# The first of each token's two expert rows is loaded and added earlier in a mixture-of-experts kernel

## The chip, the core and the metric

The kernel runs on one core of one Trainium2 chip. The metric is the device time of one execution in microseconds (us). Before the change it is 726.69 us, the median of 3 runs (726.49 to 727.76). The engines are TensorE (PE), VectorE (DVE), ScalarE (ACT), GpSimd (POOL) and SyncE (SP); SP and POOL also issue the DMAs here.

## The reference

One layer on 4 x 512 tokens of 256 numbers, all in float32: a Mamba-2 mixer (input projection, convolution, chunked scan, gate, output projection) and then a mixture of experts, each with a residual. Only the second half matters for the change:

```
logits = xt @ w_router.T                      # 2048 tokens, 8 experts
topk_w, topk_i = top_k(sigmoid(logits), 2)    # two experts for each token
topk_w = topk_w / sum(topk_w)
out  = sum over the two experts e of topk_w[e] * wd[e] @ (silu(wg[e] @ x) * (wu[e] @ x))
out += the same without a weight for two shared experts
x = x + out
```

With the inputs that the reference draws, the eight experts get 820, 850, 754, 566, 494, 258, 206 and 148 token rows.

## The kernel before

**Slots.** A slot is a tile of 128 rows that one expert works on. The rows are sorted by expert, and each expert's rows are rounded up to whole slots; there is room for `SLOTS` = 39 (numbers 0 to 38), and slots that no expert needs run as slots of the last expert. `ends[:, 1, e]` is the number of slots up to and with expert e. It is computed on the device in `count_tiles`, and `name_places` (line 1164) makes integers of such numbers for the engines to read.

**The routed loop.** For each slot POOL gathers the token rows into `xs` (line 503, two buffers), PE turns them, multiplies by the gate and up weights, turns the result and multiplies by the down weights. ACT and DVE split every operand into a high and a low part in between. The result of a slot goes from a PSUM bank to `ry` by ACT (`result`, line 766), and POOL scatters it by an indirect DMA to `chosen_y` in device memory (`send`, line 505; semaphore `ry_saved`, 16 for each send). There is one `ry`: ACT waits in `result(n)` until all sends before have landed. `chosen_y` has two parts of 2048 rows, one for each token's first chosen expert by number (k = 0, the lower one) and one for its second (k = 1), and behind them rows for slots' empty places.

**The order on ACT and PE** in a slot n: three silu pieces, the turned input of n + 1, the result of slot n - 1, the turned hidden rows of n. PE computes gate and up of slot n before the down product of slot n - 1. So a late result delays only what ACT has behind it.

**Weights.** Four places in `ring` hold experts' weights. SP loads experts 4 to 7 into places that came free (`load_split`, line 372): it waits until the last slot of expert e - 4 is computed. Expert 7 has place 3; expert 6 has place 0.

**The end.** `picked`, the buffer for the rows that come back, takes the memory of place 0 and the start of place 1. When all 39 sends have landed (`sp_.wait_ge(ry_saved, 16 * SLOTS)`), SP issues 16 loads of 256 KB: 8 groups of 2 token tiles, and for each group k = 0 and k = 1, on one semaphore for each group. Then the rows are weighed and added to `res`, 16 token tiles for each k. Eleven of the 16 tiles are DVE's, with one `scalar_tensor_tensor` (row times weight plus `res`) for each k; five (tiles 2, 5, 8, 11, 14) are shared between ACT, which weighs the row, and POOL, which adds it. The order is by tile, and within a tile k = 0 and k = 1. SP stores each group (256 KB, 8 stores) when its adds are done.

Of the kernel before, what the change touches and what calls it, by code (L numbers as in the profile page):

```python
# [8 lines left out]
ALU = mybir.AluOpType  # L9
# [3 lines left out]
P = 128  # L13
BATCH, SEQ, DM = 4, 512, 256
TILES = BATCH * SEQ // P
# [15 lines left out]
TOPK = 2  # L31
# [13 lines left out]
def program(nc, u_in, w_in_d, conv_d, head_d, norm_d, w_out_d, router_d, experts_d, out_d):  # L45
    with ExitStack() as ctx:
# [139 lines left out]
        need_f = rb("need_f", [P, SLOTS])  # L186
        need_i = rb("need_i", [P, SLOTS], mybir.dt.int32)
        free_i = rb("free_i", [P, NE - PLACES], mybir.dt.int32)
        slot_p = rb("slot_p", [P, TOPK, TILES], mybir.dt.uint32)
        slot_t = rb("slot_t", [P, TOPK, TILES], mybir.dt.uint32)  # L190
        row_of = rb("row_of", [P, TOPK, TILES])
# [34 lines left out]
        def part(j, i):  # L226
# [30 lines left out]
        part_saved = [[sem(f"part_saved{w}_{i}") for i in range(4)] for w in range(2)]  # L257
        GROUPS = 8
        POOL_ADDS = 3
        weighed, pool_added = sem("weighed"), sem("pool_added")  # L260
        counts_used, rows_filled, rows_sent, rows_ready, row_step = (
            sem(n) for n in ("counts_used", "rows_filled", "rows_sent", "rows_ready", "row_step"))
        picked_loaded = [sem(f"picked_loaded{i}") for i in range(GROUPS)]
        stage_loaded = [sem(f"stage_loaded{i}") for i in range(NSH)]
        wh_ready, wl_ready, gate_ps, up_ps, gate_ready, prod_ready, hh_ready, hl_ready, down_step, added, stored = (
# [41 lines left out]
        @block.sync  # L307
        def _(sp_):
            sp_.dma_start(res[:, 0:CH, :], res_dram(u_in)[:, 0:CH, :]).then_inc(u0_loaded, 16)
            sp_.dma_start(w_in_s[:], w_in_d).then_inc(w_in_loaded, 16)  # L310
            sp_.dma_start(conv_s[:], conv_d).then_inc(small_loaded, 16)
            sp_.dma_start(head_s[:], head_d).then_inc(small_loaded, 16)
            sp_.dma_start(norm_s[:], norm_d).then_inc(small_loaded, 16)
            sp_.dma_start(router_s[:], router_d).then_inc(small_loaded, 16)
            sp_.dma_start(w_out_s[:], w_out_d).then_inc(w_out_loaded, 16)
            sp_.dma_start(res[:, CH:, :], res_dram(u_in)[:, CH:, :]).then_inc(u_loaded, 16)
            sp_.wait_ge(win_split, 4)
            sp_.wait_ge(wout_split, 2)
            sp_.dma_start(stage[0][:], experts_d[NE]).then_inc(stage_loaded[0], 16)

            with sp_.Fori(0, BATCH) as b:
                for c in range(CH):
                    sp_.wait_ge(xn2_ready, b * CH + c + 1)
                    sp_.dma_start(xn2_d[bass.ds((b * CH + c) * P, P), :], xn2[:, c % 2, :]).then_inc(xn2_saved[c % 2], 16)

            sp_.wait_ge(x2l_ready, TILES)
            sp_.wait_ge(lg_ready, TILES)
            for i in range(2):
                sp_.wait_ge(xn2_saved[i], 16 * TILES // 2)

            def load_whole(j):

                sp_.dma_start(whole[PAIR[j]][:], experts_d[ORDER[j]]).then_inc(whole_loaded[PAIR[j]], 16)

            def save(j, first, end):
                for i in range(first, end):
                    at = slice(i * PART, (i + 1) * PART)
                    sp_.wait_ge(part_low, 4 * j + i + 1)
                    sp_.dma_start(split_d[ORDER[j]][:, :, at], ring[:, PAIR[j], :, at].bitcast(F32)).then_inc(part_saved[PAIR[j] // 2][i], 16)

            def saved(j):
                for i in range(4):
                    sp_.wait_ge(part_saved[PAIR[j] // 2][i], 16 * (j // 2 + 1))

            sp_.dma_start(stage[1][:], experts_d[NE + 1]).then_inc(stage_loaded[1], 16)
            load_whole(0)
            sp_.wait_ge(numbers_ready, 5)
            sp_.dma_start(slot_row.rearrange("(p s) o -> p (s o)", p=P), no_row[:]).then_inc(rows_filled, 16)
            sp_.wait_ge(wl_ready, NSH * PIECES)
            load_whole(1)  # L350
            save(0, 0, 4)
            save(1, 0, 2)
            saved(0)
            load_whole(2)
            save(1, 2, 4)
            saved(1)
            load_whole(3)
            sp_.wait_ge(down_step, CH * IT)
            load_whole(4)
            sp_.wait_ge(rows_sent, 16 * TOPK * TILES)  # L360
            sp_.dma_start(rows_f[:], slot_row.rearrange("(p s) o -> p (s o)", p=P)).then_inc(ring_loaded, 16)
            save(2, 0, 4)
            save(3, 0, 2)
            saved(2)
            load_whole(5)
            save(3, 2, 4)
            saved(3)
            load_whole(6)
            sp_.wait_ge(down_step, NSH * CH * IT)
            load_whole(7)  # L370

            def load_split(e):
                sp_.wait_ge(ring_loaded, 16 * (e - 3))
                sp_.dma_start(ring[:, place_of(e)].bitcast(BITS), split_d[e].bitcast(BITS)).then_inc(ring_loaded, 16)

            sp_.wait_ge(experts_ready, 3)
            for e in range(PLACES, NE):

                sp_.wait_ge(ry_ready, sp_.value_load(free_i[0:1, e - PLACES:e - PLACES + 1], min_val=1, max_val=SLOTS))
                load_split(e)  # L380

            sp_.wait_ge(ry_saved, 16 * SLOTS)
            for g in range(GROUPS):
                ts_ = slice(g * TILES // GROUPS, (g + 1) * TILES // GROUPS)
                rows_ = chosen_y[0:TOPK * TILES * P, :].rearrange("(k t p) d -> p k t d", k=TOPK, p=P)
                for k in range(TOPK):
                    sp_.dma_start(picked[:, k, ts_, :], rows_[:, k, ts_, :]).then_inc(picked_loaded[g], 16)
            for g in range(GROUPS):
                ts_ = slice(g * TILES // GROUPS, (g + 1) * TILES // GROUPS)
                pools = ts_.stop // POOL_ADDS  # L390
                sp_.wait_ge(added, NSH * TILES + TOPK * (ts_.stop - pools))
                if pools:
                    sp_.wait_ge(pool_added, TOPK * pools)
                sp_.dma_start(res_dram(out_d)[:, ts_, :], res[:, ts_, :]).then_inc(stored, 16)
            sp_.wait_ge(stored, 16 * GROUPS)

        @block.gpsimd
        def _(pool):
# [120 lines left out]
                    fetch(n + 4)  # L519
                send(n)  # L520

            done = 0
            for t in range(POOL_ADDS - 1, TILES, POOL_ADDS):
                for k in range(TOPK):
                    pool.wait_ge(weighed, done + 1)
                    if k:
                        pool.wait_ge(pool_added, done)
                    done += 1
                    pool.tensor_tensor(res[:, t, :], picked[:, k, t, :], res[:, t, :], ALU.add).then_inc(pool_added, 1)

        @block.scalar
        def _(act):
# [260 lines left out]
            routed_tile(SLOTS - 1, False)  # L793
            result(SLOTS - 1)

            for t in range(POOL_ADDS - 1, TILES, POOL_ADDS):
                act.wait_ge(picked_loaded[t * GROUPS // TILES], 16 * TOPK)
                for k in range(TOPK):
                    act.activation(picked[:, k, t, :], picked[:, k, t, :], ACT.Identity, scale=slot_w[:, k, t:t + 1]).then_inc(weighed, 1)

        @block.vector
        def _(dve):
# [361 lines left out]
            def name_places():  # L1164

                step(dve.tensor_tensor(below[:], ends[:, 1, :].rearrange("p (o e) -> p o e", o=1).broadcast_to([P, SLOTS, NE]),
                                       tile_no[:].rearrange("p (s o) -> p s o", o=1).broadcast_to([P, SLOTS, NE]), ALU.is_le))
                step(dve.tensor_reduce(expert_f[:], below[:], AX.X, ALU.add))
                step(dve.tensor_scalar(expert_f[:], expert_f[:], float(NE - 1), None, ALU.min))
                step(dve.tensor_scalar(place_n[:], expert_f[:], -1.0, 10.0, ALU.mult, ALU.add))  # L1170
                dve.tensor_scalar(place_i[:], place_n[:], PLACES - 1, None, ALU.bitwise_and).then_inc(experts_ready, 1)
                step(dve.tensor_scalar(need_f[:], expert_f[:], -2.0, 1.0, ALU.add, ALU.max))
                dve.tensor_scalar(need_i[:], need_f[:], 16.0, None, ALU.mult).then_inc(experts_ready, 1)
                dve.tensor_copy(free_i[:], ends[:, 1, 0:NE - PLACES]).then_inc(experts_ready, 1)

            def name_rows():

# [123 lines left out]
            turned(SLOTS - 1)  # L1301

            done = NSH * TILES
            for t in range(TILES):
                if t % POOL_ADDS == POOL_ADDS - 1:
                    continue
                g = t * GROUPS // TILES
                dve.wait_ge(picked_loaded[g], 16 * TOPK)
                for k in range(TOPK):
                    dve.wait_ge(added, done)  # L1310
                    done += 1
                    dve.scalar_tensor_tensor(res[:, t, :], picked[:, k, t, :], slot_w[:, k, t:t + 1], res[:, t, :],  # L1312
                                             ALU.mult, ALU.add).then_inc(added, 1)
# [407 lines left out]
```

## Time and profile before

| | |
|---|---|
| median of 3 runs | 726.69 us |
| the profiled execution, in all | 727.48 us |
| its span in the profile | 725.7 us |
| PE / DVE / ACT / POOL busy | 88% / 60% / 45% / 29% |
| mean granted clock of TensorE | 0.954 of full speed |
| chain that ended last: PE / DVE / DMA / ACT | 65% / 12% / 10% / 7% |

Times in the rows are in us from the start of the span, durations marked ns are nanoseconds. L1312 is line 1312 of the kernel. In a timeline each row has its start, its duration, the engine, the line, the operation with output and inputs, and `xN` where N instructions are merged; in brackets stands how long the engine had been idle before and what ended that. "SPq" is SP's issuing of DMAs.

### The profile page before, as it was taken

The numbers are of one execution on the slowest core, as the hardware profiler recorded it, in microseconds if no ns is written. First come the engines' busy times: TensorE is split into PE (matmuls) and PEld (weight loads), VectorE is DVE, ScalarE is ACT, GpSimd is POOL, SyncE is SP. The second block draws the span as 40 slices with busy tenths as digits, with TensorE's granted clock in tenths as the row PEclk, the third lists the DMA queues.
The fourth block names the chain that finished last, engine by engine and source line by source line (L and its number), as shares of the span: only waits on it lengthen the run. The fifth ranks groups of instructions, "written<-read, shape, count | busy, mean of one in ns | idle before, by whom it ended". The sixth has DMA issues, their size and how long they took to land.

```text
span 725.7 us, 12948 instructions
## 1 busy us (share of the span) xinstructions
PE 638.9 (88%) x3844; PEld 551.9 (76%) x3845; DVE 433.9 (60%) x871; ACT 328.7 (45%) x696; POOL 211.2 (29%) x251
## 2 busy tenths in 40 slices
PE   3969989988989869999979999999999999999920
PEld 2647868877877758788858888799898989899920
DVE  6757888887877648777637764543433433344425
ACT  3655674673693242245445452533443334334411
POOL 2024154245236310057600100332332333233213
PEclk9989999999999859999999999999999999999975
DMA  6200000000000032003989702215225163411146
GB/s 221 109 1 1 8 15 9 9 9 14 7 7 15 16 123 110 1 2 114 403 335 404 280 0 68 85 43 197 100 65 238 43 254 117 186 43 43 30 139 222
DMA packets 23230, 74.17 MB, mean 102 GB/s; under 512 B 4320, under 2 KB 14560, under 8 KB 21280
## 3 DMA queue, kind: packets, MB, share of 16 engines
q1 hardware_dynamic: 18432, 63.55, 23.2%
q0 software_dynamic: 4768, 10.25, 4.5%
q8 instruction: 15, 0.25, 0.1%
q14 instruction: 15, 0.12, 0.1%
HBM read 48.72 MB, written 25.07 MB: 102 GB/s over the span
## 4 chain that ended last, share of the span: by engine, by line
PE 65%; DVE 12%; DMA 10%; ACT 7%; issue 4%; DVEq 0%; SPq 0%; ACTq 0%; POOL 0%
PE bank L1319 16%; PE bank L1321 15%; PE bank L1320 15%; DMA chosen_y<-ry,slot_rows 5%; PE bank L1437 3%; PE bank L1643 2%; DMA whole<-experts_dram 2%; PE bank L1428 2%; DVE gate L1054 2%; DMA split_d<-ring 2%; DVE hl L1056 2%; PE bank L1420 2%; ACT hh L707 2%; PE bank L1412 2%; DVE res L1312 1%
## 5 line engine op out<-in xcount | busy, mean ns | idle before, releaser
L503 POOL DMA_INDIRECT pair<-xn_d,slot_token x39 | 37.8, 969 | 180.5 <-PE bank L1617 130.4
L1319 PE MATMUL bank<-ring,xsh 128*128 x234 | 87.2, 372 | 2.4 <-DVE xsl L1253 1.8
L1321 PE MATMUL bank<-ring,xsl 128*128 x234 | 83.6, 357 | 0.0
L1320 PE MATMUL bank<-ring,xsh 128*128 x234 | 83.5, 357 | 0.0
L1267 DVE TENSOR_TENSOR rh<-rg,bank 128x256 f32<-128x256 f32 (+1 forms) x117 | 43.3, 375 | 56.4 <-ACT rg L754 56.2
L754 ACT ACTIVATE rg<-bank 128x256 f32<-128x256 f32 (+1 forms) x117 | 40.0, 352 | 78.3 <-PE bank L1321 78.3
L1257 DVE TENSOR_TENSOR rhl<-bank,rhh 128x512 fp32r<-128x512 f32 x39 | 26.9, 691 | 70.5 <-ACT rhh L759 70.5
L1319 PE MATMUL bank<-x2h,ring 128*128 (+1 forms) x160 | 64.3, 402 | 1.9 <-DVE ring L1194 1.7
L1320 PE MATMUL bank<-x2l,ring 128*128 (+1 forms) x160 | 63.6, 398 | 0.0
L1321 PE MATMUL bank<-x2h,ring 128*128 (+1 forms) x160 | 63.6, 398 | 0.0
L508 POOL DMA_INDIRECT chosen_y<-ry,slot_rows x39 | 39.8, 1021 | 79.5 <-ACT ry L769 79.5
L1319 PE MATMUL bank<-ring,rhh 128*128 x195 | 58.0, 297 | 4.5 <-DVE rhl L1260 4.5
L707 ACT ACTIVATE hh<-gate 128x512 fp32r<-128x512 f32 x40 | 25.3, 632 | 71.4 <-DVE gate L1054 71.4
L832 DVE SCALAR_TENSOR_TENSOR acc<-xp,conv_s,acc 128x512 f32<-128x512 f32 x72 | 49.1, 745 | 9.8 <-ACT acc L552 9.8
L1321 PE MATMUL bank<-ring,rhl 128*128 x195 | 54.8, 281 | 0.0
L1320 PE MATMUL bank<-ring,rhh 128*128 x195 | 54.7, 281 | 0.0
L497 POOL DMA_INDIRECT slot_row<-row_of,slot_i x32 | 36.9, 1153 | 56.9 <-DVE slot_i L1162 47.4
L1319 PE MATMUL bank<-ring,hh 128*128 128x256 f32 x160 | 45.8, 287 | 7.8 <-DVE hl L1056 6.5
L1319 PEld LDWEIGHTS bank<-ring,xsh 128*128 128x128 f32 x234 | 44.0, 188 | 10.8 <-issue 3.0
L1320 PEld LDWEIGHTS bank<-ring,xsh 128*128 128x128 f32 x234 | 44.1, 188 | 7.1
L1321 PEld LDWEIGHTS bank<-ring,xsl 128*128 128x128 f32 x234 | 44.1, 188 | 6.6
L769 ACT ACTIVATE ry<-bank 128x256 f32<-128x256 f32 x39 | 14.9, 383 | 69.9 <-PE bank L1321 43.5
(253 smaller groups left out, 1727.1 us busy)
## 6 DMA issues: line engine op xcount, KB each, us to landing
whole<-experts_dram SPq DMA_DIRECT2D x9, 1920.0 KB, 8.4
split_d<-ring SPq DMA_DIRECT2D x16, 960.0 KB, 11.7
ring<-split_d SPq DMA_DIRECT2D x4, 3840.0 KB, 12.6
picked<-chosen_y SPq DMA_DIRECT2D x16, 256.0 KB, 5.3
xn_d<-xn SPq DMA_DIRECT2D x16, 128.0 KB, 1.7
out_dram<-res SPq DMA_DIRECT2D x8, 256.0 KB, 3.8
ahead_of<-experts_dram SPq DMA_DIRECT2D x1, 1920.0 KB, 7.5
res<-u_dram SPq DMA_DIRECT2D x1, 1536.0 KB, 9.2
```

What stands on the lines that cost most here:

```text
L497: pool.indirect_dma_start(slot_row, bass.IndirectOffsetOnAxis(ap=slot_i[:, k, t:t + 1], axis=0), row_of[:, k, t:t + 1], None).then_inc(row ...
L503: pool.indirect_dma_start(xs[:, n % 2, :], None, xn2_d, bass.IndirectOffsetOnAxis(ap=slot_token[:, n:n + 1], axis=0)).then_inc(xs_loaded[n ...
L508: pool.indirect_dma_start(chosen_y, bass.IndirectOffsetOnAxis(ap=slot_rows[:, n:n + 1], axis=0), ry[:], None).then_inc(ry_saved, 16)
L707: act.activation(hh[:, i, :], gate[:, i % 2, :], ACT.Copy).then_inc(hh_ready, 1)
L754: act.activation(rg[:, off:off + w], bank[third][:, 0:w], ACT.Silu).then_inc(rg_ready, 1)
L832: dve.scalar_tensor_tensor(acc[:, m, :], xp[:, m, w:w + SEQ], conv_w(m, w), acc[:, m, :], ALU.mult, ALU.add).then_inc(conv_step, 1)
L1257: dve.tensor_tensor(rhl[:, 0:4, :], bank[4][:].rearrange("p (i t) -> p i t", t=P), rhh[:, 0:4, :].bitcast(F32), ALU.subtract).then_inc(rhl ...
L1267: dve.tensor_tensor(rh[:, off:off + w], rg[:, off:off + w], bank[third][:, w:2 * w], ALU.mult).then_inc(rh_ready, 1)
L1319: pe.matmul(out, ah, bh, start=start, stop=False)
L1320: pe.matmul(out, ah, bl, start=False, stop=False)
L1321: return pe.matmul(out, al, bh, start=False, stop=stop)
L1437: last = pe.matmul(YB[:, h * HD:(h + 1) * HD], mt[:, h, :], xd[:, h * HD:(h + 1) * HD], start=False, stop=h == HEADS - 1)
```

## The change

SP now waits first until the sends of all slots ahead of the last expert's have landed. Their number, times 16, is a new integer `sent_i`, made by one more DVE instruction in `name_places`. Since a token's lower expert is never the last expert, all rows with k = 0 are in `chosen_y` then; SP loads them in two DMAs of 1 MB, on two semaphores of their own. When all sends have landed, SP loads the rows with k = 1 in eight DMAs of 256 KB. On DVE, ACT and POOL all adds with k = 0 come ahead of all adds with k = 1; they stand in each engine's order behind its last work for slot 38. The wait of an add on the add before it is now on the k = 0 add of the same tile.

```
+        sent_i = rb("sent_i", [P, 1], mybir.dt.int32)
...
+        POOL_TILES = [t for t in range(TILES) if t % POOL_ADDS == POOL_ADDS - 1]
+        DVE_TILES = TILES - len(POOL_TILES)
...
+        first_loaded = [sem(f"first_loaded{i}") for i in range(2)]
...
-            sp_.wait_ge(experts_ready, 3)
+            sp_.wait_ge(experts_ready, 4)
...
+            rows_ = chosen_y[0:TOPK * TILES * P, :].rearrange("(k t p) d -> p k t d", k=TOPK, p=P)
+            sp_.wait_ge(ry_saved, sp_.value_load(sent_i[0:1, 0:1], min_val=16, max_val=16 * SLOTS))
+            for h in range(2):
+                ts_ = slice(h * TILES // 2, (h + 1) * TILES // 2)
+                sp_.dma_start(picked[:, 0, ts_, :], rows_[:, 0, ts_, :]).then_inc(first_loaded[h], 16)
             sp_.wait_ge(ry_saved, 16 * SLOTS)
             for g in range(GROUPS):
                 ts_ = slice(g * TILES // GROUPS, (g + 1) * TILES // GROUPS)
-                rows_ = chosen_y[0:TOPK * TILES * P, :].rearrange("(k t p) d -> p k t d", k=TOPK, p=P)
-                for k in range(TOPK):
-                    sp_.dma_start(picked[:, k, ts_, :], rows_[:, k, ts_, :]).then_inc(picked_loaded[g], 16)
+                sp_.dma_start(picked[:, 1, ts_, :], rows_[:, 1, ts_, :]).then_inc(picked_loaded[g], 16)
             for g in range(GROUPS):
...
-                sp_.wait_ge(added, NSH * TILES + TOPK * (ts_.stop - pools))
+                sp_.wait_ge(added, NSH * TILES + DVE_TILES + ts_.stop - pools)
                 if pools:
-                    sp_.wait_ge(pool_added, TOPK * pools)
+                    sp_.wait_ge(pool_added, len(POOL_TILES) + pools)
...
-            done = 0
-            for t in range(POOL_ADDS - 1, TILES, POOL_ADDS):
-                for k in range(TOPK):
-                    pool.wait_ge(weighed, done + 1)
+            for k in range(TOPK):
+                for i, t in enumerate(POOL_TILES):
+                    pool.wait_ge(weighed, k * len(POOL_TILES) + i + 1)
                     if k:
-                        pool.wait_ge(pool_added, done)
-                    done += 1
+                        pool.wait_ge(pool_added, i + 1)
                     pool.tensor_tensor(res[:, t, :], picked[:, k, t, :], res[:, t, :], ALU.add).then_inc(pool_added, 1)
...
-            for t in range(POOL_ADDS - 1, TILES, POOL_ADDS):
-                act.wait_ge(picked_loaded[t * GROUPS // TILES], 16 * TOPK)
-                for k in range(TOPK):
+            for k in range(TOPK):
+                for t in POOL_TILES:
+                    if k:
+                        act.wait_ge(picked_loaded[t * GROUPS // TILES], 16)
+                    else:
+                        act.wait_ge(first_loaded[t * 2 // TILES], 16)
                     act.activation(picked[:, k, t, :], picked[:, k, t, :], ACT.Identity, scale=slot_w[:, k, t:t + 1]).then_inc(weighed, 1)
...
+                dve.tensor_scalar(sent_i[:], ends[:, 1, NE - 2:NE - 1], 16.0, None, ALU.mult).then_inc(experts_ready, 1)
...
-            for t in range(TILES):
-                if t % POOL_ADDS == POOL_ADDS - 1:
-                    continue
-                g = t * GROUPS // TILES
-                dve.wait_ge(picked_loaded[g], 16 * TOPK)
-                for k in range(TOPK):
-                    dve.wait_ge(added, done)
+            for k in range(TOPK):
+                for t in range(TILES):
+                    if t % POOL_ADDS == POOL_ADDS - 1:
+                        continue
+                    if k:
+                        dve.wait_ge(picked_loaded[t * GROUPS // TILES], 16)
+                    else:
+                        dve.wait_ge(first_loaded[t * 2 // TILES], 16)
+                    dve.wait_ge(added, NSH * TILES if k == 0 else done - DVE_TILES + 1)
                     done += 1
                     dve.scalar_tensor_tensor(res[:, t, :], picked[:, k, t, :], slot_w[:, k, t:t + 1], res[:, t, :],
                                              ALU.mult, ALU.add).then_inc(added, 1)
```

## Rows read from the trace of the kernel before

**Rows 1.** The page: its head, and the chain that ended last, by engine.

```profile
span 725.7 us, 12948 instructions
...
PE 65%; DVE 12%; DMA 10%; ACT 7%; issue 4%; DVEq 0%; SPq 0%; ACTq 0%; POOL 0%
```

**Rows 2.** The DMA queue's waits: total us, times, longest us.

```profile
SPq L387 <- DMA chosen_y<-ry,slot_rows: 87.0, 1, 87.0
```

**Rows 3.** The timeline of all engines over the end.

```profile
693.66 0.28 DVE L1260 TENSOR_TENSOR rhl<-bank,rhh 128x128 fp32r<-128x128 f32 x1
...
696.82 0.96 POOL L508 DMA_INDIRECT chosen_y<-ry,slot_rows  x1 [3.33 <-ACT ry L769]
699.24 8.99 SPq L387 DMA_DIRECT2D picked<-chosen_y  x16
702.73 2.11 DVE L1312 SCALAR_TENSOR_TENSOR res<-picked,slot_w,res 128x256 f32<-128x256 f32 x4 [8.79 <-DMA picked<-chosen_y]
...
705.94 1.00 DVE L1312 SCALAR_TENSOR_TENSOR res<-picked,slot_w,res 128x256 f32<-128x256 f32 x2 [1.09 <-DMA picked<-chosen_y]
...
707.30 11.61 DVE L1312 SCALAR_TENSOR_TENSOR res<-picked,slot_w,res 128x256 f32<-128x256 f32 x16 [0.36 <-DMA picked<-chosen_y]
...
710.04 0.91 ACT L799 ACTIVATE picked<-picked,slot_w 128x256 f32<-128x256 f32 x2 [1.83 <-DMA picked<-chosen_y]
...
714.14 0.91 ACT L799 ACTIVATE picked<-picked,slot_w 128x256 f32<-128x256 f32 x2 [1.82 <-DMA picked<-chosen_y]
714.72 1.69 POOL L529 TENSOR_TENSOR res<-picked,res 128x256 f32<-128x256 f32 x2 [0.56 <-ACT picked L799]
```

**Rows 4.** The output tensor's DMAs from 717 to 722: the last two stores.

```profile
L394 SPq DMA_DIRECT2D out_dram<-res x2: 372/372/372, 717.8 to 718.9; - x2
...
DMA to landing us min/median/max: 2.1/2.1/2.1
```

**Rows 5.** The DMA view of 501.5 to 503 (weight load), then of 707.3 to 708.3 (rows).

```profile
DMA packets 20, 0.61 MB, mean 410 GB/s; under 512 B 0, under 2 KB 0, under 8 KB 0
...
DMA packets 402, 0.38 MB, mean 384 GB/s; under 512 B 27, under 2 KB 402, under 8 KB 402
```

**Rows 6.** GpSimd's timeline: the sends of slots 33 and 34.

```profile
668.57 0.98 POOL L508 DMA_INDIRECT chosen_y<-ry,slot_rows  x1 [1.31 <-ACT ry L769]
...
674.62 0.98 POOL L508 DMA_INDIRECT chosen_y<-ry,slot_rows  x1 [1.30 <-ACT ry L769]
```

**Rows 7.** chosen_y: landings of all sends; first two sends (ns min/median/max, landings); last six.

```profile
DMA to landing us min/median/max: 2.4/2.4/8.5
...
L508 POOL DMA_INDIRECT chosen_y<-ry,slot_rows x2: 1689/1745/1801, 460.9 to 466.9; - x2
...
DMA to landing us min/median/max: 3.1/3.2/3.2
...
L508 POOL DMA_INDIRECT chosen_y<-ry,slot_rows x6: 958/966/983, 668.6 to 696.8; - x6
```

**Rows 8.** VectorE's timeline beside the second send (466.9).

```profile
465.53 2.23 DVE L1190 TENSOR_TENSOR ring<-whole,ring 128x960 fp32r<-128x960 f32 x2 [0.93 <-ACT ring L720]
```

**Rows 9.** ScalarE's timeline: results of four slots; beside the first a weight load starts.

```profile
580.02 0.38 ACT L769 ACTIVATE ry<-bank 128x256 f32<-128x256 f32 x1 [1.46 <-PE bank L1321]
...
589.12 0.38 ACT L769 ACTIVATE ry<-bank 128x256 f32<-128x256 f32 x1 [4.49 <-DMA chosen_y<-ry,slot_rows]
...
599.33 0.38 ACT L769 ACTIVATE ry<-bank 128x256 f32<-128x256 f32 x1 [1.46 <-PE bank L1321]
...
680.09 0.38 ACT L769 ACTIVATE ry<-bank 128x256 f32<-128x256 f32 x1 [1.46 <-PE bank L1321]
```

**Rows 10.** Three stretches: us, each engine's busy us, granted clock, DMA share, GB/s.

```profile
248.70:272.60 23.90, 17.16 (x61) 14.12 (x61) 10.55 (x18) 9.65 (x20) 3.53 (x12) 0.50 0.29 108
498.50:511.50 13.00, 12.53 (x83) 11.17 (x82) 4.60 (x12) 4.51 (x14) 3.89 (x4) 1.00 0.89 348
714.10:721.10 7.00, 0.00 (x0) 0.00 (x0) 4.36 (x8) 0.91 (x2) 1.61 (x3) 0.50 0.63 220
```

## The prediction, made before the changed kernel ran

> **What bounds the kernel now.** I read the page first: the span is 725.7 us, and the chain that ended last is 65% TensorE, 12% VectorE and 10% DMA [rows 1]. The change touches only what comes after the last expert's tiles begin, so I read the waits of the DMA queue next: it stands 87.0 us, from its last weight load on, before it may load the routed rows [rows 2]. The timeline of the end shows what follows. VectorE has nothing after its part of the last tile (693.66 + 0.28 = 693.94); the last send leaves at 696.82, and the loads are issued from 699.24, when it has landed [rows 3]. From there to 721.04, where the last store lands (the last issue at 718.9 and 2.1 us more), no matmul runs: 21.8 us of pure tail [rows 3, 4]. Inside the tail VectorE is the bound once rows are there: its first add starts at 702.73, it waits for rows before 705.94 and 707.30, and then runs 16 adds without a gap for 11.61 us, to 718.91, that is 0.73 us each, while the last rows land already at 714.1 (ScalarE's wait for them ends at 714.14) [rows 3]. A single add costs 0.50 us when GpSimd is quiet (2 adds in 1.00), so the rest of the 0.73 is GpSimd adding beside it [rows 3]. So the tail has two limits close together: 4 MB of rows at 0.38 MB in 1.0 us, and 22 adds [rows 3, 5].
>
> **The change part by part.** Which tile lets the early load go: the reference's router sends 820, 850, 754, 566, 494, 258, 206 and 148 rows to the eight experts, which is 7, 7, 6, 5, 4, 3, 2 and 2 tiles. The last expert's first tile is number 34 of 39 (from 0), and tiles 36 to 38 are empty but run. The early loads wait for the send of tile 33, which leaves at 668.57 and lands 2.4 us later, at 671.0 [rows 6, 7]. That is 28.2 us ahead of the last landing at 699.22, so 2 MB land long before they are wanted: even at the tail's pace, where 2 MB took from 699.24 to about 708.65 (worked out below), they are there by 680.4.
>
> *Loads at the end.* Eight loads of 256 KB go instead of sixteen. They are the same in size, number and queue as the first eight of before, which are groups 0 to 3, so I take their landings from there: two at 702.7, four at 705.9, six at 707.3 (VectorE's waits end there) [rows 3]. The eighth isn't seen in a wait, as VectorE is busy; the tenth landed at 710.0 (ScalarE, 710.04), halfway between the two is 708.65 [rows 3]. So the last second rows land at 708.65 instead of 714.1: 5.5 us earlier.
>
> *Adds of the first rows.* Eleven on VectorE from 693.94 on, at 0.50 to 0.73 us: 5.5 to 8.0 us, done by 699.4 to 702.0, ahead of the first landing at 702.7. Five ScalarE weighings after its last result (some 0.5 us each) and five GpSimd adds at 0.85 (two in 1.69) after the last send ends, 697.8 + 4.3 = 702.1 [rows 3]. Cost: nothing, hidden under the last tile's matmuls, its send and the first load. If that cover went (early rows late), eleven adds, 8 us, would come back.
>
> *The last send.* This is the price I do charge. VectorE is now busy when GpSimd issues the last send. Of the 39 sends of before the six at the end take 0.96 to 0.98 us; the first two take 1.69 and 1.80 and land after 3.1 and 3.2 us rather than 2.4. What is special about them is that VectorE then ran ring<-whole,ring, two tensors in SBUF, where beside the late sends it read a bank (rhl<-bank) [rows 3, 7, 8]. The added scalar_tensor_tensor reads picked and res, two tensors in SBUF as well. So the bounds are 0 (the 2.4 of the steady sends) and 0.8 (3.2 - 2.4); I take 0.8, the nearest row by kind of operands. Everything behind the last send moves by it: the last second rows land at 709.45. The Trainium skill (GPSIMD Engine Reference, section 8, Key points) says that GpSimd shares its SBUF interfaces with VectorE and contends with VectorE instructions that have two SBUF inputs. By that rule the 0.8 is due, by the six late sends it would be nothing; the two slow sends side with the rule.
>
> *Adds of the second rows.* From 705.9 + 0.8 = 706.7 VectorE has seven adds left (tokens' tiles 6, 7, 9, 10, 12, 13, 15). At the 0.73 of before that is 5.1 us, to 711.8; the last one may not start before 709.45 and so ends at 710.2 at the earliest. GpSimd's last: 709.45, ScalarE to the add's start 0.58 (714.14 to 714.72), one add 0.85, 710.9 [rows 3]. VectorE decides: 711.85. The waits between an add and the one before it on the same tile are gone from the order of the code, but two dependent adds took 1.00 before, so that is worth nothing [rows 3].
>
> *Stores.* The last of eight is issued at 711.9 and takes 2.1 us when it is alone, as the last two of before [rows 4]: 714.0. The other bound is traffic: loads landed at 709.45, their bytes through about one group's spacing earlier (1.35 us, 707.3 to 708.65; an estimate), then 2.1 MB of stores at 0.38 MB in 1.0 us [rows 5], 5.5 us: 713.6. Both bounds agree, so I take 714.0 against 721.04 before: **7.0 us gained**. Behind the last store nothing changes.
>
> *The early loads and the tiles beside them.* 2 MB now move from 671.0 to about 680 beside the send of tile 34, issued at 674.62. The trace has a like case: each load of an expert's weights is issued beside a send, and the send then lands after up to 8.5 us instead of 2.4; ScalarE sits 4.49 us before 589.12 for it, and three tiles take 599.33 - 580.02 = 19.31 us instead of 3 x 6.05 = 18.15: 1.2 us lost [rows 6, 7, 9]. Against the same price here speaks, first, time: the send of tile 34 isn't waited for before 680.09, 5.5 us after it leaves, so it may be 3.05 us late for nothing [rows 6, 9]. Second, the pieces: weight loads move in packets of 30 KB (0.61 MB in 20), row loads in packets of 1 KB (0.38 MB in 402) [rows 5], and a send that has to take turns with 1 KB packets can't wait long. Bounds 0 and 1.2; I take 0. The Trainium skill (DMA: Bandwidth & Descriptors, section Queues, rings and completion order) says that a DMA engine goes round robin between its queues, a packet at a time. By that rule the price here is near 0; by the weight loads' row alone it would be 1.2.
>
> *Small pieces.* One more VectorE instruction of 128x1 in name_places, on the path in the shared experts' stage: between 0 and the 0.28 of the shortest row shown, I take 0.1 [rows 3]. SP's read of sent_i and its new wait fall into the 87.0 us where SP stands anyway, and behind them SP has only the old wait and the second rows' loads [rows 2]: nothing. The last gather of token rows, issued between the sends of tiles 33 and 34, may also be slowed by the early loads; its rows are wanted four tiles later, 24 us: nothing.
>
> Sum: -7.0 + 0.1 = -6.9. The profiled execution took 727.48 in all (span 725.7 and 1.8 around it), which makes 720.6; the median of the runs is 726.69, and on it I predict **719.8**.
>
> **The rivals.**
> *Both charges are void or over-paid:* the last send isn't held (-0.8) and VectorE's seven adds go at 0.50, as GpSimd is idle between its fewer adds, ending at the earliest bound (GpSimd's 710.1 without the 0.8). Store 2.1 more: 712.2 and the traffic's 712.8, so 712.9, which makes 718.8. For it: GpSimd has five adds, not ten. Against: the two slow sends.
> *The send of tile 34 is held as by a weight load:* +1.2, 721.0. Against it the 3.05 us and the packets above.
> *Stores become the bound:* SP issues them behind the loads and they reach only the pace of 714.1 to 721.1, where stores run nearly alone: 220 GB/s [rows 10]. 2.1 MB then take 9.5 us from 708.35: 717.9, 3.9 more, 723.7. Against: that stretch was starved by VectorE's adds, not slow in itself.
> *The early load isn't early:* it comes with the last send after all. Then 4 MB and 22 adds are again in the tail, 726.7, no change. The wait count speaks against it.
> *Slower, by TensorE's clock:* the granted clock falls to half (1.2 of 2.4 GHz) in 248.7 to 272.6, 23.9 us, in which TensorE was busy 17.16 us [rows 10]. If a held send opens a gap at tile 35 and the clock falls there, 14 us at half speed, in which 7 us of matmuls are done, eat the 7 us gained; a stretch as long as that one costs 12, so 719.8 + 12 = 732. Against: in the collision with a weight load (498.5 to 511.5) TensorE stays busy 12.53 of 13.0 and the clock at 1.00 [rows 10].
>
> **How the numbers follow.** Forecast 0.60 (its own range 719.0 to 720.7), void charges 0.15, held send 0.14, stores 0.05, not early 0.02, clock 0.04. From 717.8 to 722.8 holds the first three and a miss of one microsecond beyond them: 0.88, less my doubt about the landings taken over. This kernel can tell 0.2% (1.5 us, 725.2 to 728.1) from no change: faster 0.94, same 0.02, slower 0.04.
>
> **What would show it.** Right: two loads of 1 MB issued at 671.0, landed by 680; the send of tile 34 landing before 680.1 and ScalarE's ry of tile 35 at 680.1; VectorE's eleven adds from 693.9 with no wait; the last send 1.7 to 1.8 us long and landing at 700.0; the last second rows at 709.4; the last store landed at 714.0. Wrong: ScalarE waiting for chosen_y after 680.1, a last send of 0.96 us, a gap between VectorE's last add and the last landing of over 3 us, or second rows that land no sooner than before.

## The result and the profile after

| | before | changed |
|---|---|---|
| median | 727.64 us (20 runs, 724.7 to 733.1) | 724.67 us (20 runs, 719.9 to 731.3) |
| profiled execution, its span | 727.48, 725.7 | 725.13, 723.4 |

The ratio, over the runs in the fast state (one of the changed kernel's, at 731.3, was in the slow one), is 0.995 with an interval of 0.993 to 0.9971. The change makes the kernel 3.6 us faster (2.1 to 5.1), where 6.9 were predicted; the measured time lies above the stated range of 717.8 to 722.8.

The timeline of the changed kernel, with the lines that answer to [rows 3] and [rows 6]. Columns are start, duration, engine, line, operation, and in brackets the idle time before and what ended it:

```profile
673.65 1.01 SPq L390 DMA_DIRECT2D picked<-chosen_y  x2
...
677.25 0.98 POOL L515 DMA_INDIRECT chosen_y<-ry,slot_rows  x1 [1.33 <-ACT ry L774]
...
683.26 0.38 ACT L774 ACTIVATE ry<-bank 128x256 f32<-128x256 f32 x1 [1.96 <-DMA chosen_y<-ry,slot_rows]
...
696.55 4.44 DVE L1323 SCALAR_TENSOR_TENSOR res<-picked,slot_w,res 128x256 f32<-128x256 f32 x11
...
698.85 0.38 ACT L774 ACTIVATE ry<-bank 128x256 f32<-128x256 f32 x1 [2.97 <-PE bank L1332]
...
699.51 2.31 POOL L515 DMA_INDIRECT chosen_y<-ry,slot_rows  x1 [3.33 <-ACT ry L774]
...
703.28 3.95 SPq L394 DMA_DIRECT2D picked<-chosen_y  x8
...
707.27 7.48 SPq L401 DMA_DIRECT2D out_dram<-res  x8
...
709.80 4.55 DVE L1323 SCALAR_TENSOR_TENSOR res<-picked,slot_w,res 128x256 f32<-128x256 f32 x7 [0.36 <-DMA picked<-chosen_y]
...
712.76 0.51 ACT L807 ACTIVATE picked<-picked,slot_w 128x256 f32<-128x256 f32 x1 [1.06 <-DMA picked<-chosen_y]
713.34 0.72 POOL L534 TENSOR_TENSOR res<-picked,res 128x256 f32<-128x256 f32 x1 [0.57 <-ACT picked L807]
```

What the reader is to see. The early loads leave at 673.65, with the last expert's tiles, and VectorE's eleven first-row adds run from 696.55 without a wait. The last send's instruction takes 2.31 us instead of 0.96. ScalarE's wait for the last rows ends at 712.76, 9.5 us after the first of the eight loads was issued. VectorE ends at 714.35. But everything here is late: the result of tile 38 is taken at 698.85, where before it was 696.17. So I read all ends from that row on ("from tile 38" below). The stores in the changed kernel, as [rows 4] has them for the last two of before:

```profile
L401 SPq DMA_DIRECT2D out_dram<-res x8: 372/372/565, 707.3 to 714.4; - x8
...
DMA to landing us min/median/max: 3.8/4.1/5.9
```

The last is issued at 714.37 and lands 3.8 us later, at 718.2. The span nevertheless ends at 723.4, 5.2 us behind that.

The views leave out one kind of record which turned out to matter: behind GpSimd's last add, write or send the trace has a record named DRAIN. This table has, for the traces of ten kernels, in us from tile 38's result: when the first load of rows behind the last send is issued, when the last store lands, when that drain's record begins and how long it is, and the end, which is the start of the trace's last record, 0.05 us before the span is over. The last two columns are stretches of TensorE's stream in the shared experts' stage, from matmul 1620 to 1800 and from 1920 to 2280, in us.

```
kernel              load  store landed  drain from, took  end    1620-1800  1920-2280
before              3.07  24.86         19.50   9.83      29.51  31.27      62.12
changed             4.42  19.33         14.46   9.84      24.48  31.83      63.14
e1_after_again      4.42  19.25         14.33   9.84      24.35  31.83      63.09
e2_no_shift         4.42  19.06         14.13   9.97      24.28  31.27      62.33
e3_only_sent        3.07  24.37         19.02   9.83      29.03  31.83      63.12
e4_four_ahead       3.08  17.87         12.92   9.85      22.95  31.83      63.18
e5_three_mended     3.08  18.18         13.25  10.05      23.49  31.27      62.28
e6_half_stores      3.08  15.17         12.43   9.84      22.45  31.27      62.29
e9_pool_first_only  3.07  17.86          2.41  11.75      18.22  31.27      62.32
e10_one_more_pool   3.07  18.61         13.12   9.20      22.50  31.27      62.31
```

The change took 5.03 us off the end (29.51 to 24.48) and put 1.58 us into the two stretches (0.56 and 1.02). That is 3.45 us, and the runs side by side say 3.6. The experiments below test both readings.

The record of the drain can open while GpSimd still works, so its length varies. What doesn't vary is when it closes: 9.07 to 9.08 us after GpSimd's last add, write or send has ended, in all fourteen traces (before, changed and twelve experiments). In the eleven traces in which the drain closes behind the last store's landing, the end follows it by 0.18 us; in the other three (e9, e11, e12) it follows the last store's landing by 0.36 us.

The experiments were each timed beside the kernel before, and the ratios are to it. e6, e7, e8 and e10 were run once, for their traces alone.

### The profile page after: what moved, and what is told of

Read it like the earlier page. It is cut to its first block, busy times and chain, and to the rows that moved or that the text cites. A ratio compares the mean times of both kernels' runs of the same rounds, so it can differ in the third digit from the quotient of the medians.

```text
span 723.4 us, 12957 instructions
## 1 busy us (share of the span) xinstructions
PE 640.4 (89%) x3844; PEld 553.6 (77%) x3845; DVE 431.6 (60%) x872; ACT 328.7 (45%) x696; POOL 212.3 (29%) x251
## 4 chain that ended last, share of the span: by engine, by line
PE 67%; DMA 11%; DVE 9%; ACT 6%; issue 4%; DVEq 1%; SPq 0%; ACTq 0%; POOL 0%
PE bank L1330 16%; PE bank L1331 15%; PE bank L1332 15%; DMA chosen_y<-ry,slot_rows 5%; PE bank L1448 3%; DMA whole<-experts_dram 2%; PE bank L1439 2%; PE bank L1654 2%; PE bank L1423 2%; DMA split_d<-ring 2%; PE bank L1431 1%; DVE hl L1064 1%; DVE gate L1062 1%; ACT hh L712 1%; ACT xc L577 1%
```

## Is the loss ahead of the tail real?

**The same kernel again.**

> The changed kernel unchanged. In the first pair of profiles the tail (ScalarE's ry of tile 38 to the last store's landing) shrank from 24.85 to 19.33 us, 5.5 us, but tile 38 came 2.68 us later. Theory A (scatter): the 2.68 us belong to the one execution; in this profile the ry of tile 38 lies anywhere within 3 us of 696 to 699, the tail again takes 19.3 within 0.2, and the paired gain is near 5 us (ratio 0.993). Theory B (the change slows what comes before the tail): the ry of tile 38 is again 2 to 3 us late (698.5 to 699), and the gain is 3 us (0.9955).

Measured: ratio 0.995 (0.9928 to 0.9971). Tile 38's result at 696.8, the last store 19.25 us from it. So the place of tile 38 scatters between executions by 2 us (theory A), and still the gain stayed at 3.6 us; the 5 us of theory A are at the very edge of the interval. Neither theory was right as put: the 2.68 us were mostly scatter, but the two stretches of the table were again 0.56 and 0.97 us longer than before.

**sent_i where it moves nothing.**

```
-        free_i = rb("free_i", [P, NE - PLACES], mybir.dt.int32)
-        sent_i = rb("sent_i", [P, 1], mybir.dt.int32)
+        free_i = rb("free_i", [P, NE - PLACES + 1], mybir.dt.int32)
+        sent_i = free_i[:, NE - PLACES:NE - PLACES + 1]
```

> The changed kernel, with sent_i in the unused padding behind free_i, so that the 13 buffers behind it (hh, hl, gate, xsh and so on) lie where they lay before instead of 32 bytes on. Theory B1 (addresses): matmuls of the shared experts go back from 0.399 to 0.392 us, tile 38's ry comes 2 us earlier than in the changed kernel, ratio to it 0.997. Theory A: no difference to the changed kernel (within 1 us in the paired times).

Measured: ratio 0.9914 (0.9888 to 0.994), and both stretches are back: 31.27 and 62.33. Tile 38's result came at 698.59, not 2 us earlier; that place scatters by more than the effect, so it is the stretches that decide. TensorE's groups from 416 to 446 us (busy us, mean ns of one), in e1:

```profile
L1331 PE MATMUL bank<-x2l,ring 128*128 x28 | 11.0, 394 | 0.0
...
L1332 PE MATMUL bank<-ring,hl 128*128 128x256 f32 x30 | 8.6, 285 | 0.0
L1331 PE MATMUL bank<-ring,hh 128*128 128x256 f32 x30 | 8.5, 284 | 0.0
```

and in e2, whose instructions are the same:

```profile
L1331 PE MATMUL bank<-x2l,ring 128*128 x29 | 11.3, 389 | 0.0
L1331 PE MATMUL bank<-ring,hh 128*128 128x256 f32 x31 | 8.7, 280 | 0.0
...
L1332 PE MATMUL bank<-ring,hl 128*128 128x256 f32 x30 | 8.4, 281 | 0.0
```

In these groups the mean matmul is 4 to 5 ns longer with the buffers 32 bytes on, also in the one that reads none of the moved ones (x2l and ring stayed where they were). Over the 540 matmuls of the two stretches the loss of 1.58 us is 2.9 ns each. The step expected (0.399 to 0.392) was larger than what came.

**Only sent_i, on the kernel before.**

```
+        sent_i = rb("sent_i", [P, 1], mybir.dt.int32)
...
-            sp_.wait_ge(experts_ready, 3)
+            sp_.wait_ge(experts_ready, 4)
...
+                dve.tensor_scalar(sent_i[:], ends[:, 1, NE - 2:NE - 1], 16.0, None, ALU.mult).then_inc(experts_ready, 1)
```

> The kernel before, with only sent_i's buffer, its instruction and SP's longer wait added; nothing at the end is changed. Theory B (the cost sits in these): 2 to 2.7 us slower than before (729 to 730). Theory A: same as before, at most 0.1 us for one more instruction; tail 24.85 us.

Measured: ratio 1.0013 (0.9992 to 1.0034), which is 0.95 us and can't be told from nothing by itself; of theory B's 2 to 2.7 us the interval excludes only what is over 2.5, and the 1.56 of the traces are inside. In the trace both stretches have the long value, 31.83 and 63.12, with nothing of the end changed. All fourteen traces divide so: the five with sent_i's own buffer have 31.83 and 63.1 to 63.2, the eight in which hh and hl lie as before have 31.27 and 62.1 to 62.3, and e8 lies between.

**Which buffer.** e7 and e8 are e5 (below), in which nothing is moved, with unused bytes in front of gate alone, and in front of hh (so hh, hl and gate move).

```
+        rows.enter_context(nc.sbuf_tensor("pad", [P, 8], F32))
...
+        rows.enter_context(nc.sbuf_tensor("pad", [P, 16], F32))
```

The first line is e7's, ahead of gate; the second is e8's, ahead of hh.

> e5 with 32 unused bytes a partition ahead of gate alone, the last of hh, hl and gate. If it is gate's address that slows the shared experts' matmuls, the stretch between matmuls number 1920 and 2280 takes 1.0 us longer than in e5, as in the four kernels in which all three lay 32 bytes on; if it is hh or hl, nothing.

> e5 with 64 unused bytes ahead of hh, so hh, hl and gate lie 64 bytes on, the other buffers not at all. If any move costs: 1.0 us or more in the stretch between matmuls 1920 and 2280. If the cost has a period of 64 bytes: nothing. If it was one of the other buffers moved then (slot_p to slot_token), nothing either.

Measured: e7 31.27 and 62.16, nothing; e8 31.62 and 62.88, 0.35 and 0.60 us longer than e5. So gate's place costs nothing, and that of hh or hl costs 0.95 us at 64 bytes, with every small buffer of the router where it was. The 1.58 us at 32 bytes are more; whether by the step itself or by the small buffers that moved too isn't separated. Why a matmul is 4 ns slower for it isn't settled: hh and hl are written by ScalarE and VectorE while TensorE reads, and nothing here separates these.

## What sets the end

**The last send.** VectorE's first four adds go ahead of its part of tile 38 (`turned`); `add_rows(k, first, end)` is the loop of adds as before, made a function:

```
+        AHEAD = 4
...
+            routed_tile(SLOTS - 2, False)
+            add_rows(0, 0, AHEAD)
+            turned(SLOTS - 1)
+            add_rows(0, AHEAD, DVE_TILES)
+            add_rows(1, 0, DVE_TILES)
```

> The changed kernel with four of VectorE's eleven first-row adds placed ahead of its part of tile 38, in the 2.4 us in which it waits for ScalarE, so that the other seven end before the last send is issued. Theory C (two-SBUF-input adds hold the last send): the send's instruction goes from 2.31 back to 0.96 us and lands 2.4 instead of 3.75 us after its start, the tail shrinks by 1.35 us to 18.0. Rival C2 (the early loads or something else holds it): the send stays at 2.31, tail 19.3.

Measured: ratio 0.9938 (0.9912 to 0.9964), end at 22.95 instead of the 24.28 to 24.48 of the three traces without it. The timeline of e4:

```profile
696.26 1.67 DVE L1320 SCALAR_TENSOR_TENSOR res<-picked,slot_w,res 128x256 f32<-128x256 f32 x4
...
699.53 2.85 DVE L1320 SCALAR_TENSOR_TENSOR res<-picked,slot_w,res 128x256 f32<-128x256 f32 x7
...
702.50 0.96 POOL L516 DMA_INDIRECT chosen_y<-ry,slot_rows  x1 [3.33 <-ACT ry L775]
```

The seven adds end at 702.38, the send starts at 702.50 and takes 0.96. Theory C holds: same adds, same work, only not beside the send. In the changed kernel the adds end at 700.99 and the send at 701.82, 0.83 later; in e12 below, with sixteen adds in a row, the send takes 4.26 us and ends 0.84 after them. So it isn't a fixed 0.8 us: in both, the send's instruction ends only after VectorE's whole run of adds has.

**Semaphores.** e5 has no buffer moved, four adds ahead, and the two early loads count on stage_loaded from 16 to 32 in place of two new semaphores.

> The changed kernel with three mends: sent_i in the padding behind free_i (no buffer moves), four of VectorE's first-row adds ahead of its part of tile 38, and no new semaphores (the two first-row loads count on the two semaphores of the shared experts' weights, from 16 to 32). From the last two runs: ry of tile 38 to the last store's landing 17.9 us, last send 0.96 us. The end behind the last landing took 5.1 to 5.2 us in all four kernels with the new semaphores, 4.65 in the two without. Theory S (the two semaphores cost it): 4.65 here. Rival S2 (something else of the new end): 5.1. Paired gain by the sum, with the 2 us of the moved buffers back: 5.5 + 1.4 + 0.45 = 7.3 us without the scatter, ratio 0.990; if the address theory is void, 0.9925.

Measured: ratio 0.9934 (0.9905 to 0.9962), end at 23.49, 5.31 behind the last store. Theory S fell: the time behind the last store isn't the semaphores'. The sum's 0.990 was missed too, if narrowly.

**Half the stores.**

```
-                sp_.dma_start(res_dram(out_d)[:, ts_, :], res[:, ts_, :]).then_inc(stored, 16)
+                sp_.dma_start(res_dram(out_d)[:, ts_.start:ts_.start + 1, :], res[:, ts_.start:ts_.start + 1, :]).then_inc(stored, 16)
```

> e5 with the second tile of each store left out (128 KB instead of 256 KB each, half of the output isn't written). Theory T (the stores are bound by the DMA traffic behind the loads, 0.68 us each, not by the adds): the last store lands 2.1 us after its issue, about 15.9 us after tile 38's ry instead of 17.9. Rival T2 (the last add sets the end): the last landing follows the last issue by 3.8 to 4.1 us as before and the end stays at 17.9.

Measured, in the view of e6's stores:

```profile
DMA to landing us min/median/max: 1.7/2.6/4.8
```

The last store lands 1.7 us after its issue, at 15.17 from tile 38, 3.0 us before e5's: theory T is right on the stores. But the end came only 1.04 us earlier, 7.3 us behind the last store. The stores set their own end, not the kernel's. What moved by exactly that much was the drain's end, 23.31 to 22.27 (GpSimd's last add began 0.82 us earlier and took 0.22 less). From this the next theory was formed.

**GpSimd's drain.** e9 is e5 with the second rows of GpSimd's five tiles given to VectorE; ScalarE weighs only the five first rows. GpSimd's part:

```
-            for k in range(TOPK):
-                for i, t in enumerate(POOL_TILES):
...
+            for i, t in enumerate(POOL_TILES):
+                pool.wait_ge(weighed, i + 1)
+                pool.tensor_tensor(res[:, t, :], picked[:, 0, t, :], res[:, t, :], ALU.add).then_inc(pool_added, 1)
```

> e5, but GpSimd (with ScalarE's weighing) adds only its five first rows; all sixteen second rows are VectorE's. In all profiles so far GpSimd's last instruction is a drain of 9.8 to 10.1 us that begins with its last add, and the span ends 0.2 us after it, 4.6 to 7.3 us after the last store has landed. Theory D (that drain sets the end, the stores don't): here it begins some 6 us after tile 38's ry and is over by 16.5, so the last store decides: landed at 18.2, end at 18.6, where e5 had 23.5; 4.9 us gained on e5, and the paired ratio to before near 0.985. Rival D2 (a fixed time after the last store, 5.1 us): end at 23.3 and the ratio of e5, 0.993.

Measured: ratio 0.984 (0.9812 to 0.9868), 716.73 us against 727.78. The last store lands where it did (17.86), and the end is 0.36 us behind it, at 18.22. The timeline of e9:

```profile
697.71 0.96 POOL L512 DMA_INDIRECT chosen_y<-ry,slot_rows  x1 [3.39 <-ACT ry L768]
698.69 3.44 POOL L528 TENSOR_TENSOR res<-picked,res 128x256 f32<-128x256 f32 x5
...
707.98 2.47 DVE L1302 SCALAR_TENSOR_TENSOR res<-picked,slot_w,res 128x256 f32<-128x256 f32 x6 [0.59 <-DMA picked<-chosen_y]
```

GpSimd is done at 702.1, and VectorE alone adds the second rows no later than the two did together: 13.40 from tile 38, where e5 had 13.64.

The counter-test gives GpSimd one tiny instruction back:

```
+            pool.wait_ge(picked_loaded[GROUPS - 1], 16)
+            pool.memset(no_row[:, 0:1], 0.0).then_inc(pool_added, 1)
```

> e9 with one instruction more: when the last second rows have landed, GpSimd writes one column of a buffer that nobody reads any more. Theory D: GpSimd's drain begins there, about 12.7 us after tile 38's ry, takes 9.8 us and the end is at 22.7 again, 4 us later than in e9. Rival D3 (the drain is so long because of GpSimd's adds beside VectorE, not as such): the drain is short and the end stays at 18.6.

The timeline of e10:

```profile
707.12 0.10 POOL L530 MEMSET no_row<- 128x1 f32 x1 [8.06 <-DMA picked<-chosen_y]
```

One instruction of 0.10 us, needed by nobody, and the end is at 22.50 instead of 18.22, with the last store landed at 18.61. The drain's record from 13.12 is 9.20 long, the write and 9.08 behind it. Theory D holds in both directions: taking GpSimd's last work away frees the end, and putting any back sets it again. What the drain waits for, no run shows.

**Both kernels without GpSimd at the end.** One number, on the kernel before and on the changed one:

```
-        POOL_ADDS = 3
+        POOL_ADDS = 99
```

> The kernel before with one number changed: GpSimd and ScalarE get no adds, VectorE does all 32 at the end. Theory D: GpSimd's drain begins with its last send, 0.65 us after tile 38's ry, and is over by 11; the stores set the end. 32 adds at 0.52 from 702.7 end at 719.4 instead of 718.9, the last store lands at 721.5, and the end comes 0.3 later, 721.8, where it was 725.7: 3.9 us faster without any early load, ratio 0.9947. Rival (stores or adds decide before): 0.5 us slower, 1.0007.

> The changed kernel with the same number changed: VectorE does all 16 first-row and all 16 second-row adds. Theory D: end 0.4 us after the last store, which lands 19.3 to 19.8 us after tile 38's ry (held last send of 1.35 us and moved buffers still in): end at 19.9 instead of 24.5, 4.6 us faster than the changed kernel, ratio to before 0.988 to 0.989. The change then brings 24.9 + 0.4 - 19.9 = 5.4 us on top of e11, if both are measured without GpSimd at the end.

The timeline of e11:

```profile
696.40 0.38 ACT L769 ACTIVATE ry<-bank 128x256 f32<-128x256 f32 x1 [2.98 <-PE bank L1321]
...
697.06 0.96 POOL L508 DMA_INDIRECT chosen_y<-ry,slot_rows  x1 [3.33 <-ACT ry L769]
...
705.83 15.43 DVE L1312 SCALAR_TENSOR_TENSOR res<-picked,slot_w,res 128x256 f32<-128x256 f32 x28 [0.84 <-DMA picked<-chosen_y]
```

e11: ratio 0.9971 (0.9946 to 0.9996), so the rival's 1.0007 is out; the end is 27.33 us from tile 38, 2.2 less than before, where 3.9 less was expected. The adds end 1.9 us later in the span than expected, 1.6 from tile 38 (0.55 and not 0.52 us each), and although they end 2.1 us later than before as well (24.86 from tile 38 against 22.75), the kernel is faster. Before the change, then, the last store had 4.3 us to spare (29.51 - 24.86, less the 0.36 that the end needs behind it in e9).

The timeline of e12:

```profile
693.43 6.41 DVE L1323 SCALAR_TENSOR_TENSOR res<-picked,slot_w,res 128x256 f32<-128x256 f32 x16
...
695.76 0.39 ACT L774 ACTIVATE ry<-bank 128x256 f32<-128x256 f32 x1 [2.99 <-PE bank L1332]
...
696.42 4.26 POOL L515 DMA_INDIRECT chosen_y<-ry,slot_rows  x1 [3.35 <-ACT ry L774]
```

e12: ratio 0.9908 (0.9876 to 0.994), a little less than the 0.988 to 0.989 expected; the end is 21.84 us from tile 38. I had expected 19.9: the send, held by sixteen adds, costs 2 us more than I had allowed. Between e11 and e12 the change is worth 27.33 - 21.84 = 5.5 us at the end, against 5.4 expected. That it agrees is in part luck: e11 ended 1.6 us and e12 1.9 us later than expected, for different reasons.

## Why the prediction was wrong, by its own steps

**Which tile lets the early load go; first rows hidden: right.** The loads leave when tile 33's send has landed, at 673.65, 29.6 us ahead of the loads of the second rows at 703.28. The eleven adds took 4.44 us, 0.40 each, below the 0.50 to 0.73 taken. They meet no adds of GpSimd's, and an add no longer waits for the one before it. I had put that wait at nothing; with GpSimd out of the way it is 0.15 us an add (0.55 in e11, which has it, 0.40 in e12, which hasn't).

**Landings of the eight loads: right.** 9.45 us from the first issue to the last landing (taken: 9.41, from groups 0 to 3 of before [rows 3]).

**The last send, 0.8 us: right mechanism, too small.** 1.35 us (4.41 against 3.05 from tile 38 to its landing). The rows at hand [rows 7, 8] had a run of two VectorE instructions ending soon; the added run lasted longer. The Trainium skill's rule on shared SBUF interfaces (GPSIMD Engine Reference, section 8, Key points) was the right one to weigh: the trace agrees, 2.31 us for the instruction beside adds with two SBUF inputs and 0.96 in e4 without them.

**Adds of the second rows: slightly too long.** VectorE's last seven took 4.55 us, 5.1 were taken.

**Stores: the term was too small.** The last one took 3.8 us and not the 2.1 of a store alone: it stood behind others, and all but the last land some 0.68 us apart (with half the bytes, in e6, the last took 1.7). The traffic bound, which I put at 4.15 us behind the last rows, was 5.45 (712.73 to 718.18): the estimate that the loads' bytes are through 1.35 us ahead of their last landing failed. From tile 38 the last store landed at 19.33, where 714.0 - 696.17 = 17.83 was predicted. Of the 1.5 us, 0.55 are the send and 0.9 the stores, counted from the last rows' landing.

**"Behind the last store nothing changes": the step that failed.** The sum took the last store as what sets the end. GpSimd's drain does, in both kernels: 19.50 + 9.83 = 29.3 of 29.5 before, 14.46 + 9.84 = 24.3 of 24.5 after. The last store gained 5.53 us, and 0.5 of that was lost behind it. The gain at the end is therefore what GpSimd's last add gained, 5.04 us. My own working had it: ScalarE's weighing and the add's start at 709.45 + 0.58 = 710.03, 13.86 from tile 38 and 5.6 earlier than before. With the right end the term would have been 5.6 and not 7.0, the forecast 721.2, and the errors in the stores would not have mattered. The sign was there to be read: 4.7 us between the last landing and the span's end, taken as fixed.

**"Small pieces", 0.1 us: the other step that failed.** The new instruction costs nothing that can be seen, but its 4-byte buffer moved hh and hl by 32 bytes, 1.58 us in the two stretches measured. I had priced the instruction and not the allocation.

**What the miss is made of.** The forecast was 719.8, the median 724.67: 4.9 us. About 1.0 is the start, since three runs of the kernel before had a median of 726.69 and twenty have 727.64. 2.0 are the end (7.0 against 5.03), 1.5 the moved buffers (0.1 against 1.58). The 0.4 left over is inside the scatter.

**The send of tile 34: price right, reason half wrong.** It was held: 6.0 us to landing instead of 2.4, although row loads move in packets of 1 KB. Its last part lands at 683.24, just behind the last of the early loads at 682.86. ScalarE waited till 683.26, and the step from tile 34's result to tile 35's was 6.67 us instead of 6.14, but the next was 5.53 instead of 6.04; from tile 33 to 38 it is 28.31 against 28.25. The slack argument carried it alone, and even it was overrun by 0.5 us, which the next tile gave back. The argument from packet sizes is refuted as a size: the delay was 3.6 us, where a weight load's was up to 6.1. So is what I had drawn from the Trainium skill (DMA: Bandwidth & Descriptors, section Queues, rings and completion order), that turns by the packet make the price near 0. The page's packet holds several descriptors, and I had taken the profile's 1 KB packets for it; whichever it is, the measurement decides.

Of the rivals none happened as written: no clock fall (the granted clock is 1.00 from 671 to 699), no late early load. Two happened in part: the send of tile 34 was held, but without the 1.2 us, and the stores did queue, with 320 GB/s moved from 712.7 to 718.2 and not 220 (that rival's 708.35 should by its own terms have been 709.45 - 1.35 = 708.1).

## What to carry to other kernels

Before crediting a tail, ask which engine's last instruction the span's end follows, with its drain: a gap between the last landing and the end of the span is a finding, not a constant. In a kernel like this one, try giving GpSimd nothing in the last 10 us, even where the other engines then work longer: e9, with e5's mends, is 1.6% faster than the kernel before, where the change alone brought 0.5%. And look for padding for a new small buffer, as in e2: what it moves can cost more than what it is for.

## What the runs showed of the hardware

- GpSimd's drain at the program's end closes 9.07 to 9.08 us after that engine's last add, write (0.10 us) or send has ended, in fourteen traces of fourteen.
- A send issued on GpSimd beside a run of VectorE adds with two SBUF inputs ends 0.83 to 0.84 us after that run (instruction times 2.31 and 4.26 us instead of 0.96).
- VectorE's 128x256 adds take 0.55 us each where every add waits for the one before it (e11) and 0.40 where none does (e12).
- With hh and hl 32 bytes further on (and the small buffers ahead of them), TensorE's matmuls were 4 to 5 ns longer (280 to 284, 389 to 394) from 416 to 446 us; with hh and hl 64 bytes on, the two stretches were 0.35 and 0.60 us longer instead of 0.56 and 1.0.
- A send beside 2 MB of loads in 1 KB pieces landed after 6.0 us instead of 2.4.
